# Attention products directly behind the score burst in the middle rounds of a head

## The chip, the cores and the metric
The kernel runs on the 8 cores of one Trainium2 chip. Each core works on 4 of the 32 sequences and the cores exchange nothing. The metric is the device time in microseconds of the slowest core. The profiled execution comes from one run; its span is the time from the first to the last instruction of a core.

## The reference
A transformer layer on x of 32 x 2048 x 1024, in float32 outside the kernel:

```python
x = x + attn(layernorm(x))          # 16 heads of 64, causal: key k is seen by queries q >= k
x = x + ffn(layernorm(x))
# attn: softmax(q k^T / 8) v over each head, then out_w, out_b
# ffn:  s = x Win + bin_;  h = relu(s * W1 + b1);  g = sum_h h * W2 + b2;  out = g Wout + bout
```

## The kernel before
All matmuls take bfloat16 operands. A core does its 4 x 2048 tokens in 16 passes i of 512 tokens, i % 4 being the quarter of a sequence (pass 15 is cut into two half blocks). `plan` writes one list of steps by hand-made rules, and each of the five engines walks that list and issues what concerns it, so the list is the order of the work on every engine.

A head of a pass is cut into rounds of two slots. A slot is one tile of scores of 128 partitions x up to 1024 columns, two key tiles of 128 against the queries of the pass. `slots_of` gives 2, 4, 6, 8 slots for i % 4 = 0, 1, 2, 3, so 1, 2, 3, 4 rounds per head. The last round holds the diagonal and is masked by GpSimd. `Round.first` and `Round.last` mark the ends; a middle round is neither. The steps are:

- "S" of round n: TensorE makes both slots of scores (L702, four pairs or fewer of 64-row matmuls, two at a time in the two halves of the array), ScalarE then takes the exponentials (L902) into `s_probs`, four buffers, of which round n uses two. Before it writes, ScalarE waits for `attended` of round n - 2.
- "A" of round n: TensorE multiplies the probabilities by the values (L725, 16 matmuls of 65 columns in a round that isn't last, 10 in a last one of a full pass), each slot's half when `expd` has its exponential, or `masked` where the slot has a mask. Only for a last round does VectorE follow (reciprocal L824, product L828) and SyncE then transpose ("CT").
- the projections and the feed-forward part: chains of 8 matmuls of 512 columns (L671) of the kinds QK, V, OP, SC, FC, and single matmuls WO (L765). A chain is dealt out in parts of 2 matmuls between the score burst S(n + 1) and the product A(n), as `pace` says, the ratio of TensorE's planned work to ScalarE's. When a chain has ended its bank is evicted by VectorE (L866 adds OP and WO to the row, L794 adds the bias for Q and K, L803 copies V), in some passes by ScalarE.

Scores have two slots of PSUM (psS), and a third where `SLOTS` is 3, which is i % 4 = 3. The third takes the two banks that chains otherwise use, so in those passes all chains go through the one bank psF, and `stop` ends the parts of a round at a chain's end. The first matmul of a chain waits for `free` of its bank. The first matmul of a slot waits for the exponential that used that slot last.

So the order on TensorE is S(n + 1), parts, A(n), S(n + 2), parts, A(n + 1), and so on.

Of the kernel before, what the change touches and what calls it, by code (L numbers as in the profile page):

```python
# [67 lines left out]
def rounds_of(blk, nst):  # L68
    i, t0, nt = blocks(nst)[blk]
    slots = slots_of(i, t0, nt)  # L70
    return [Round(blk, i, t0, nt, h, n == 0, n + 2 == len(slots), slots[n:n + 2])
            for h in range(NH) for n in range(0, len(slots), 2)]
# [199 lines left out]
def round_us(r):  # L272

    even = EVEN[r.i % NG]
    if r.nt < 4:
        streams = sum(max(p[4] for p in s.pieces[k:k + 2]) for s in r.slots for k in range(0, len(s.pieces), 2))
        products = sum(r.t0 + r.nt - p[3] // 128 for s in r.slots for p in s.pieces)
        return 0.19 + streams / 2400, products * 0.029, sum(0.08 + 0.000836 * (s.c1 - s.c0) for s in r.slots)
    if r.last:
        return 0.576, 10 * 0.029, 1.20 + even * 0.642  # L280
    return 0.688, 16 * 0.029, 1.842


def plan(nst):

    out = []

    def add(kind, i, a=0, b=0, c0=0, c1=8):
        out.append(Step(kind, i, a, b, c0, c1))

    def put(tok, c0=0, c1=8):
        kind, st, a, b, _, side = tok
        add(kind, st, a, b, c0, c1)
        if c1 == 8:
            for k in side:
                add(*k)

    for t in range(4):
        add("LX", 0, t)
    for t in range(4):  # L300
        add("LS", 0, 0, t)
        if t % 2:
            add("LR", 0, 0, t // 2)
            for q in (t - 1, t):
                add("LN", 0, 0, q)
                add("T1", 0, q)
    for t in range(2):
        add("LX", 1, t)
    for k in range(2):
        add("QK", 0, 0, k)  # L310
    for t in range(4):
        add("V", 0, t, 0)

    clock, ended_at = 0.0, {}
    flat = [r for b in range(nst + 1) for r in rounds_of(b, nst)]
    add("S", 0, 0)
    n = 0
    for i in range(nst + 2):
        C, H = tokens(i, nst)
        rs = rounds_of(i, nst) if i <= nst else []  # L320
        nc_, nh, at, spent, acted = 0, 0, 0, 0.0, 0.0
        begun = clock
        behind = [flat[min(n + 1 + m, len(flat) - 1)] for m in range(len(rs))]
        work = [round_us(b)[0] + round_us(r)[1] for r, b in zip(rs, behind)]
        exps = [round_us(b)[2] for b in behind]
        pace = (MM_US * (8 * len(C) + len(H)) + sum(work)) / max(1e-9, sum(exps))

        def take_short(forced=False):
            nonlocal nh, spent, clock
            if nh < len(H) and H[nh][4] <= nc_ and (forced or ready(H[nh])):  # L330
                put(H[nh])
                nh += 1
                spent += MM_US
                clock += MM_US
                return True
            return False

        def ready(tok):
            for kind, after, lag in LAGS if i >= nst - 1 else ():
                if tok[0] == kind and clock < ended_at.get((after, tok[1]), -99.0) + lag:  # L340
                    return False
            return True

        def take_part(forced=False):
            nonlocal nc_, at, spent, clock
            if nc_ >= len(C):
                return False
            if not forced and not at and not ready(C[nc_]):
                return False
            clock += PART * MM_US  # L350
            if at + PART == 8:
                ended_at[C[nc_][0], C[nc_][1]] = clock
            put(C[nc_], at, at + PART)
            spent += PART * MM_US
            at += PART
            if at == 8:
                nc_, at = nc_ + 1, 0
            return True

        for m, r in enumerate(rs):  # L360
            spent += work[m]
            acted += exps[m]
            clock = max(clock + work[m], begun + acted - exps[m])
            if n + 1 < len(flat):
                nxt = flat[n + 1]
                while any(c[:4] == ("QK", nxt.i, nxt.h // 2, 1) for c in C[nc_:]):
                    take_part(True)
                add("S", nxt.i, n + 1)
            while any(c[:4] == ("V", r.i, 3, r.h // 8) for c in C[nc_:]):
                take_part(True)  # L370
            short = stop = False
            while spent < pace * acted - PART * MM_US / 2 and not stop:
                if not short and not at and take_short():
                    short = True
                elif not take_part():
                    break
                stop = SLOTS[r.i % NG] == 3 and not at
            add("A", r.i, n)
            if r.last and r.h % 2:
                add("CT", r.blk, r.h // 2)  # L380
            n += 1
        while nc_ < len(C) or nh < len(H):
            if at or not take_short(True):
                take_part(True)
    return out
# [22 lines left out]
def build_program(nseq=NSEQ):  # L408
# [21 lines left out]

    nst = nseq * NG
    steps = plan(nst)
    rounds = [r for b in range(nst + 1) for r in rounds_of(b, nst)]

# [628 lines left out]
```

## Time and profile before
| | |
|---|---|
| median of 3 runs | 1837.25 us |
| lowest and highest | 1835.16 and 1960.96 us |
| span of the profiled execution, slowest core | 1835.9 us |
| spans of the 8 cores | 1823.9 to 1835.9 us |
| TensorE busy | 1677.4 us, 91% |
| ScalarE busy | 1291.7 us, 70% |
| VectorE busy | 803.2 us, 44% |
| mean granted clock of TensorE, core 4 | 0.977 |

The highest of the three runs lies far above the other two, which agree within 0.2%. Busy time of TensorE (PE) is modelled at the matmuls' ends: they overlap, so the starts are what to read. A row of the timeline gives the start, the length until the last end, the engine, line and operation, the tiles, and how many instructions were merged into it; in brackets stands idle time of the engine ahead of it with what ended it.

### The profile page before, as it was taken

Reading aid. Unit: us, or ns where it says so; the run is one execution under the profiler, and the core shown is the slowest. Engines: PE = TensorE matmul, PEld = TensorE weight load, DVE = VectorE, ACT = ScalarE, POOL = GpSimd, SP = SyncE. Lnnn points to the kernel's source line nnn. Section 1 sums busy time; section 2 is a strip of 40 time slices with the busy share of each in tenths; the row PEclk is TensorE's granted clock in tenths of the full one; section 3 lists DMA queues with packets and bytes.
Section 4 is the critical chain, followed back from the end, with each engine's and each line's share of the span. In section 5 each row is a group of like instructions: output and inputs, shape, how many; then the busy total and the mean of one; then the engine's idle time right before and its main releaser. Section 6 shows DMA issues by size and latency. Waiting matters only on the chain.

```text
span 1835.9 us, 40861 instructions; the slowest of 8 cores (1823.9 to 1835.9 us)
## 1 busy us (share of the span) xinstructions
PE 1677.4 (91%) x16002; PEld 835.1 (45%) x16002; DVE 803.2 (44%) x1673; ACT 1291.7 (70%) x1738; POOL 495.5 (27%) x665
## 2 busy tenths in 40 slices
PE   3779999999899999999999999999999999999885
PEld 1334445445444445445444445545544444545542
DVE  2423535444374534354255534544346454433433
ACT  0235687888836688878945688778873768888883
POOL 0222324122142423113133422313114241313211
PEclk8889999999999999999999999999999999999987
DMA  7674545253263636244245734434226454323113
GB/s 148 116 140 117 122 124 111 58 134 82 56 167 94 169 84 151 56 122 102 45 124 117 176 78 131 117 90 116 50 82 163 139 121 124 83 53 110 45 33 128
DMA packets 332558, 196.22 MB, mean 107 GB/s; under 512 B 289295, under 2 KB 305679, under 8 KB 332368
## 3 DMA queue, kind: packets, MB, share of 16 engines
q1 hardware_dynamic: 326912, 184.64, 39.7%
q0 software_dynamic: 4656, 8.92, 3.3%
q8 instruction: 128, 2.10, 0.5%
q14 instruction: 62, 0.51, 0.1%
q10 hardware_dynamic: 800, 0.05, 0.0%
HBM read 85.00 MB, written 33.55 MB: 65 GB/s over the span
## 4 chain that ended last, share of the span: by engine, by line
PE 65%; ACT 10%; DVE 7%; SPq 6%; DMA 6%; issue 5%; POOL 1%; DVEq 0%; ACTq 0%; POOLq 0%
PE psS L671 21%; PE psF L671 20%; PE psS L702 12%; PE psO L725 11%; ACT s_probs L902 7%; SPq L651 3%; ACT s_ct L916 3%; DVE s_xln L853 2%; DVE s_st L839 2%; DMA s_xl<-x 1%; DMA s_xr<-x 1%; DMA s_xlnT<-s_xln 1%; DMA s_wv<-wv_r 1%; SPq L625 1%; PE psS L765 1%
## 5 line engine op out<-in xcount | busy, mean ns | idle before, releaser
L902 ACT ACTIVATE s_probs<-psS 128x1024 bf16<-128x1024 f32 (+2 forms) x1280 | 1065.6, 899 | 402.2 <-PE psS L702 398.3
L976 POOL TENSOR_TENSOR s_probs<-s_probs,s_tril 128x256 bf16<-128x256 bf16 x512 | 338.4, 680 | 1252.3 <-ACT s_probs L902 1251.9
L725 PEld LDWEIGHTS psO<-s_v,s_probs 128*128 128x128 bf16 x8704 | 351.4, 98 | 183.9 <-issue 40.1
L725 PE MATMUL psO<-s_v,s_probs 128*128 128x65 bf16 x8704 | 374.7, 194 | 26.2 <-DVE s_combn L828 20.2
L702 PE MATMUL psS<-s_qx,s_k 64*128 64x512 bf16 (+2 forms) x1392 | 357.1, 337 | 19.1 <-ACT s_probs L902 18.7
L702 PE MATMUL psS<-s_q,s_k 64*128 64x512 bf16 (+2 forms) x1392 | 357.1, 337 | 18.1 <-ACT s_probs L902 10.3
L671 PE MATMUL psF<-s_xlnT,s_wqk 128*128 128x512 bf16 x984 | 255.2, 388 | 27.9 <-DMA s_xlnT<-s_xln 25.4
L671 PE MATMUL psS<-s_xlnT,s_wqk 128*128 128x512 bf16 x1064 | 268.1, 384 | 4.0 <-DMA s_wqk<-wqk_p 4.0
L824 DVE RECIPROCAL s_rc<-psO 128x4 f32<-128x4 f32 (+1 forms) x272 | 47.1, 173 | 333.7 <-PE psO L725 332.4
L671 PEld LDWEIGHTS psS<-s_xlnT,s_wqk 128*128 128x128 bf16 x1064 | 95.2, 98 | 144.4 <-issue 48.3
L671 PEld LDWEIGHTS psF<-s_xlnT,s_wqk 128*128 128x128 bf16 x984 | 85.9, 99 | 163.0 <-issue 69.7
L985 POOL TENSOR_TENSOR s_xr<-s_xr,s_ob 128x512 f32<-128x512 f32 x124 | 143.0, 1172 | 19.5 <-DMA s_xr<-x 19.5
L671 PE MATMUL psS<-s_wv,s_xlnT 128*128 128x512 bf16 x536 | 133.4, 386 | 8.2 <-DMA s_wv<-wv_r 8.2
L671 PE MATMUL psF<-s_wv,s_xlnT 128*128 128x512 bf16 x488 | 127.5, 388 | 11.8 <-DMA s_xlnT<-s_xln 10.7
L671 PE MATMUL psF<-s_ow,s_ct 128*128 128x512 bf16 x496 | 129.0, 385 | 0.1
L866 DVE TENSOR_TENSOR s_xr<-psF,s_xr 128x512 f32<-128x512 f32 x124 | 85.2, 687 | 98.2 <-PE psF L671 71.4
L671 PE MATMUL psS<-s_ow,s_ct 128*128 128x512 bf16 x528 | 127.7, 380 | 0.0
L866 DVE TENSOR_TENSOR s_xr<-psS,s_xr 128x512 f32<-128x512 f32 x124 | 84.5, 684 | 79.7 <-PE psS L671 44.4
L916 ACT ACTIVATE s_ct<-s_xln,s_b,s_w 128x512 bf16<-128x512 f32 (+1 forms) x136 | 99.6, 795 | 26.3 <-DVE s_xln L873 26.3
L828 DVE TENSOR_TENSOR s_combn<-psO,s_rc 128x256 bf16<-128x256 f32 (+1 forms) x272 | 111.2, 409 | 9.4
L702 PEld LDWEIGHTS psS<-s_qx,s_k 64*128 64x128 bf16 x1392 | 89.2, 94 | 49.5 <-ACT s_probs L902 29.7
L702 PEld LDWEIGHTS psS<-s_q,s_k 64*128 64x128 bf16 x1392 | 89.2, 94 | 48.7 <-ACT s_probs L902 19.4
(71 smaller groups left out, 1024.4 us busy)
## 6 DMA issues: line engine op xcount, KB each, us to landing
s_xl<-x SPq DMA_DIRECT2D x64, 512.0 KB, 4.7
s_xr<-x SPq DMA_DIRECT2D x64, 512.0 KB, 5.3
out<-s_xr SPq DMA_DIRECT2D x62, 512.0 KB, 3.1
s_qx<-s_q SPq DMA_DIRECT2D x256, 64.0 KB, 2.0
s_k<-s_kst SPq DMA_DIRECT2D x512, 32.0 KB, 1.9
s_wqk<-wqk_p POOLq DMA_DIRECT2D x8, 512.0 KB, 7.8
s_ct<-s_combn SPq DMA_TRANSPOSE x136, 2.4
s_wv<-wv_r POOLq DMA_DIRECT2D x4, 512.0 KB, 7.1
```

What stands on the lines that cost most here:

```text
L651: e.dma_start(dst[64 * par:64 * par + 64, :, hd, :], src[64 * hd:64 * hd + 64, :, par, :]).then_inc(k_in[u], 16)
L671: mm = e.matmul(psF[f][0:rows, 0:mv.shape[-1]], lhs(c), mv, start=c == 0, stop=c == 7, skip_group_check=True)
L702: mm = e.matmul(psS[:, o:o + nq], s_k[lo:lo + 64, ko:ko + 128], q[lo:lo + 64, u * QB + q0:u * QB + q0 + nq], start=True, stop=True, skip_g ...
L725: mm = e.matmul(psO[:, k * 65:(k + 1) * 65], P[:, o:o + 128], s_v[:, (kt * NH + r.h) * 65:(kt * NH + r.h + 1) * 65], start=opening, stop=r ...
L824: w.on(e.reciprocal(rc, ov[:, :, 64:65]), attended, a + 1).then_inc(recipd, 1)
L828: w.on(e.tensor_tensor(dst, ov[:, :, 0:64], rc.broadcast_to([128, nt, 64]), ALU.mult), recipd, head + 1).then_inc(normed, 1)
L839: e.bn_stats(s_st[a][:, b * 12 + h * 6:b * 12 + h * 6 + 6], src[:, h * 512:(h + 1) * 512]).then_inc(stat[a], 1)
L866: w.on(e.tensor_tensor(xr, psF[bank[key]], xr, ALU.add), *filled(key)).then_inc(free[bank[key]], 1)
L902: w.on(e.activation(s_probs[(a % 2) * 2 + j][:, c0:c1], psS[:, o + c0:o + c1], AF.Exp, bias=0.0, scale=0.125), scored, 2 * a + j + 1).then ...
L916: e.activation(s_ct[i % 2][:, a * QB + tk.start:a * QB + tk.stop], s_s[i][:, tk], AF.Relu, bias=s_b1[:, a:a + 1], scale=s_w1[:, a:a + 1]). ...
L976: w.on(e.tensor_tensor(dg, dg, tri, ALU.mult), expd, 2 * a + j + 1).then_inc(masked, 1)
L985: e.tensor_tensor(x, x, s_ob[:, c], ALU.add).then_inc(biased, 1)
```

## The change
In a middle round the "A" step is put right behind the "S" step of the next round (and behind V parts that the round itself needs), in front of the parts. In first and last rounds, and where a head has only one or two rounds, it stays behind the parts.

```diff
             while any(c[:4] == ("V", r.i, 3, r.h // 8) for c in C[nc_:]):
                 take_part(True)
+            early = not r.last and not r.first
+            if early:
+                add("A", r.i, n)
             short = stop = False
             while spent < pace * acted - PART * MM_US / 2 and not stop:
...
                 stop = SLOTS[r.i % NG] == 3 and not at
-            add("A", r.i, n)
+            if not early:
+                add("A", r.i, n)
```

## Rows read from the trace of the kernel before

**Rows 1.** Spans and mean granted TensorE clock of the two dies.
```profile
die 0 (median of its cores): 1827.2 us, clock 0.979
die 1 (median of its cores): 1830.0 us, clock 0.979
```

**Rows 2.** The page, part 1: busy us, share of the span, instructions.
```profile
PE 1677.4 (91%) x16002; PEld 835.1 (45%) x16002; DVE 803.2 (44%) x1673; ACT 1291.7 (70%) x1738; POOL 495.5 (27%) x665
```

**Rows 3.** Busy time by window (length, engines, clock, DMA): passes 2 and 3.
```profile
258.00:373.00 115.00, 112.14 (x1149) 56.84 (x1148) 52.59 (x107) 93.37 (x120) 30.07 (x40) 1.00 0.44 107
373.00:512.00 139.00, 131.16 (x1468) 67.67 (x1467) 56.99 (x113) 118.60 (x146) 31.16 (x42) 0.99 0.34 87
```

**Rows 4.** Instructions grouped by line, pass 3: busy, mean ns, idle before and releaser.
```profile
L902 ACT ACTIVATE s_probs<-psS 128x1024 bf16<-128x1024 f32 (+2 forms) x130 | 112.8, 948 | 18.1 <-PE psS L702 17.6
```

**Rows 5.** Timeline of TensorE, head 4 of pass 3, rounds 113 to 115.
```profile
410.11 0.38 PE L702 MATMUL psS<-s_q,s_k 64*128 64x512 bf16 x1
...
412.73 0.61 PE L671 MATMUL psF<-s_ow,s_ct 128*128 128x512 bf16 x2
413.17 0.64 PE L725 MATMUL psO<-s_v,s_probs 128*128 128x65 bf16 x16
413.75 0.39 PE L702 MATMUL psS<-s_qx,s_k 64*128 64x512 bf16 x1
...
413.98 0.38 PE L702 MATMUL psS<-s_qx,s_k 64*128 64x512 bf16 x1
...
414.29 1.90 PE L671 MATMUL psF<-s_ow,s_ct 128*128 128x512 bf16 x8
```

**Rows 6.** The same, pass 2: the one place with attention, part, scores.
```profile
259.41 0.47 PE L725 MATMUL psO<-s_v,s_probs 128*128 128x65 bf16 x10
259.72 0.38 PE L765 MATMUL psS<-s_wout,s_g 65*128 65x512 bf16 x1
260.03 0.39 PE L702 MATMUL psS<-s_q,s_k 64*128 64x512 bf16 x1
```

**Rows 7.** The end of the kernel: a window's clock, then TensorE's timeline there.
```profile
1775.00:1779.00 4.00, 4.00 (x39) 2.19 (x37) 0.46 (x2) 3.73 (x5) 0.67 (x1) 0.50 0.00 0
1775.73 0.42 PE L702 MATMUL psS<-s_qx,s_k 64*128 64x256 bf16 x1
...
1776.08 1.06 PE L725 MATMUL psO<-s_v,s_probs 128*128 128x65 bf16 x16
...
1777.69 0.42 PE L702 MATMUL psS<-s_q,s_k 64*128 64x256 bf16 x1
...
1778.04 0.61 PE L671 MATMUL psF<-s_ct,s_fmat 128*128 128x512 bf16 x1
```

**Rows 8.** Timeline of VectorE behind the chain that ends in round 114.
```profile
413.37 0.69 DVE L866 TENSOR_TENSOR s_xr<-psF,s_xr 128x512 f32<-128x512 f32 x1 [1.35 <-PE psF L671]
```

**Rows 9.** Timeline of TensorE, rounds 115 and 116: a chain that waits.
```profile
415.81 0.38 PE L671 MATMUL psF<-s_ow,s_ct 128*128 128x512 bf16 x1
...
417.00 0.60 PE L671 MATMUL psF<-s_ow,s_ct 128*128 128x512 bf16 x2
```

**Rows 10.** Timelines of VectorE and TensorE, heads 13 and 14 of pass 3.
```profile
489.62 0.75 DVE L794 TENSOR_SCALAR s_q<-psF,s_bqk 128x512 bf16<-128x512 f32 x1 [2.47 <-PE psF L671]
...
493.13 0.64 DVE L866 TENSOR_TENSOR s_xr<-psF,s_xr 128x512 f32<-128x512 f32 x1
493.92 0.59 PE L765 MATMUL psF<-s_wout,s_g 65*128 65x512 bf16 x1 [2.01 <-DVE s_xr L866]
```

**Rows 11.** Timeline of TensorE, a burst of pass 2 behind ScalarE.
```profile
339.98 0.28 PE L702 MATMUL psS<-s_qx,s_k 64*128 64x256 bf16 x1 [0.53 <-ACT s_probs L902]
```

**Rows 12.** Timelines of ScalarE (round 113) and TensorE (head 11) in pass 3.
```profile
408.76 1.94 ACT L902 ACTIVATE s_probs<-psS 128x1024 bf16<-128x1024 f32 x2 [0.31 <-PE psS L702]
473.85 0.39 PE L702 MATMUL psS<-s_q,s_k 64*128 64x512 bf16 x1 [0.89 <-ACT s_probs L902]
```

**Rows 13.** Timeline of TensorE, head 14 of pass 3: a product behind a mask.
```profile
501.93 0.27 PE L725 MATMUL psO<-s_v,s_probs 128*128 128x65 bf16 x3 [0.24 <-POOL s_probs L976]
```

## The prediction
> **What bounds the kernel now.** I read the page first, then the spans of the cores, then the busy times of the two kinds of pass that the edit touches, and last the instructions of TensorE in order of time. In the page the reader should see that TensorE is busy for 1677.4 of 1835.9 us and ScalarE for 1291.7 [rows 2]; the two dies are within 3 us of each other at the same clock [rows 1], so the profiled execution is a normal one. The edit acts on rounds that are neither first nor last in their head. A head has `len(slots)/2` rounds, which is 1, 2, 3, 4 for i % 4 = 0, 1, 2, 3 and 2 in the two half blocks of pass 15. So there are 16 such rounds in each of the passes 2, 6, 10, 14 and 32 in each of 3, 7, 11: 64 + 96 = 160. In pass 2 TensorE is busy for 112 of 115 us and ScalarE for 93; in pass 3 for 131 of 139 us, and ScalarE for 119 [rows 3]. TensorE is the bound in both, and in pass 3 ScalarE is close behind it: its exponentials wait there for scores for only 17.6 us in all [rows 4]. What counts is therefore time in which TensorE stands still, and a new standstill is made good only where it would have waited anyway.
>
> **What moves, and what does not.** Only TensorE reads an "A" step of a middle round: VectorE and SyncE act on the last round of a head, ScalarE and GpSimd on none. No DMA, eviction, exponential or mask is added or dropped, and `spent`, `clock` and the banks come out the same, as an "A" step enters none of these sums. Per middle round 16 weight loads and 16 matmuls of L725 change places with 1 to 8 matmuls of L671 or L765. The exponentials of round n+2 wait for `attended`, that is for A(n), but their scores S(n+2) stand behind A(n) on TensorE in both orders, so an earlier A(n) lets no exponential start earlier. I see nothing that the edit could speed up on ScalarE.
>
> **Term 1, the seams.** Old order, by the starts in [rows 5]: last score pair to part 0.31 (413.98 to 414.29), part to attention 0.22 (412.73 + 0.22 to 413.17), attention to the next scores 0.58 (413.17 to 413.75). The new order has three other seams. Attention to part: 259.41 to 259.72 is 0.31 for ten matmuls of 0.03, so nothing is added; part to scores: 259.72 to 260.03 is 0.31 [rows 6]. So 16 matmuls take 0.48 to 0.49, and the sum is 0.31 + 0.22 + 0.58 = 1.11 for the old and s + 0.49 + 0.31 for the new, where s is scores to attention. At full clock no row shows s. At a granted clock of 0.50 it is 0.35 (1775.73 to 1776.08) where scores to a chain part is 0.35 too (1777.69 to 1778.04) [rows 7]. I take s = 0.31 as for a part, and the term is 0. Bounds: s could be as low as the streaming time, 0.217 (the step in a chain: 8 matmuls take 1.90 [rows 5], the last of them 0.38 [rows 9], so 1.52 / 7), 160 x -0.09 = -15 us; from above I allow the half clock's 0.35, 160 x 0.04 = +6 us.
>
> **Term 2, the bank of the chains in passes 3, 7, 11.** There the third pair of score banks is in use, so every chain goes to the one bank psF and cannot open before the eviction of the chain before it is over; `stop` ends a round's parts at a chain's end for that reason. The cover is what stands between the two chains. Before, it was A and S: in [rows 5] the chain's last matmul starts at 412.95 (412.73 + 0.22) and the next chain opens at 414.29, 1.34 later. VectorE's eviction starts 0.42 after that last matmul, at 413.37, and takes 0.69 [rows 8]. How early could the chain have opened? [rows 9] has a round that does wait: last matmul 415.81, chain opens at 417.00, 1.19 later. With the change A(n) no longer stands between a chain that ends in the second middle round and one that opens in the last round. The cover is part to scores 0.31, the burst 0.23 (413.75 to 413.98) and scores to part 0.31, together 0.85. New standstill: 1.19 - 0.85 = 0.34. For a Q or K chain the eviction takes 0.75 (489.62 [rows 10]), so 0.40. From the first to a middle round, and from middle to middle, A stays in between (2 A and S, or S and A), so no wait comes there. By the order that `plan` gives, the chain closes in the second middle round and another opens in the last one in heads 2, 3, 4, 8, 9, 13 and 14 of each of these passes. For heads 2 to 4 and 8, 9: 3 x 0.34 + 2 x 0.40 = 1.8 us; head 14 (one WO matmul behind another) 0.34; head 13 falls into the wait of term 4. Sum 2.2 us a pass, 6.5 us in three. From below it is 0 only if TensorE waits for ScalarE right behind; from above head 13 counts too, 7.6.
>
> **Term 3, the attention product waits for its own probabilities.** In passes 2, 6, 10, 14 the score burst in front of A(n) has already waited for the same exponential (0.53 of wait ahead of 339.98 [rows 11]), so nothing new. In 3, 7, 11 with three score slots the second half of S(n+1) waits only for exponential (n,0), and A(n) also needs (n,1), which ends one exponential later. The second half of A(n) would start 0.31 + 8 x 0.03 = 0.54 behind the second score pair. Example, round 113: pair at 410.11 [rows 5], so 410.65; its exponentials (the two from 408.76 for 1.94) end at 410.70 [rows 12], and TensorE follows an end by about 0.06: 0.11 of wait. Six such rounds a pass cost 0.10 to 0.15 while TensorE sets the pace: 0.8. Where the score pair itself waits for ScalarE (0.89 ahead of 473.85 [rows 12]) the following A has 0.25 to 0.38 to wait, in seven middle rounds a pass. There ScalarE sets the pace, and TensorE has waits of this kind to give, so I count 0.4 of the 2.4. Sum 1.2 a pass, 3.6 in three; from above 3.2 a pass, 9.6; from below 0.
> Behind a waiting A stand ready chain parts, and they wait with it: at 501.93 TensorE stands for 0.24 for a mask with score matmuls behind it that wait for nothing [rows 13]. The Trainium skill says the same in "TensorE: Matmul & The Clock Gate", part 3 (The mechanism): matmuls run in strict order, only weight loads are pulled ahead. If ready matmuls could pass, this term would be 0 and the time 1845.
>
> **Term 4, one chain of VectorE.** In head 13 the chain QK(u=4) is 8 matmuls in a middle round. VectorE then runs without a gap from its eviction at 489.62 over the statistics of a new tile to the eviction of WO at 493.13, and TensorE stands for 2.01 until 493.92 [rows 10]. What comes before that chain's end moves this point one for one: A(n), 0.49, plus its own wait, up to 0.38, so 0.5 to 0.87; I take 0.8 a pass, 2.4 in three. If VectorE has a slack that the rows don't show, 0.
>
> **Sum.** 0 + 6.5 + 3.6 + 2.4 = 12.5 us on a span of 1835.9. Less about 0.5 for a chain that opens in a middle round and waited before: 12. The median shown, 1837.25, is 1.4 above the span: forecast 1837 + 12 = 1849 us.
>
> **Rivals.**
> A, the forecast: the cover of the bank is lost and the waits add up, 1842 to 1858. Chance 0.67.
> B, it is absorbed: a stall of TensorE lets ScalarE catch up and later waits for it shrink by as much. For it speaks the wait of 0.89 in head 11; against it that the chains of heads 2 to 9 run with no such wait, and that ScalarE idles for scores 17.6 us in this pass. What is left is half of term 2, about 3 us: 1836 to 1841, at 1840. Chance 0.22.
> C, not slower: s is the bare 0.217. Then term 1 is -15, and with the other terms at 12.5 the time is 1835, from 1822 with them at 0. It decides from s below 0.31 - 12.5/160 = 0.23. Against it: [rows 7] has no difference between attention and part behind a burst. The Trainium skill, "TensorEngine Tiling (Array Packing)", Key Properties, has TensorE drained at a change of the tiling mode; the score matmuls use 64 rows and A 128, so by that page s keeps its 0.09. Chance 0.06.
> D, slower by over 2%: in passes 3, 7, 11 the stalls shift TensorE so that every middle round is late at its exponential as in head 11. Then all 96 wait 0.38, 36.5 us, and with terms 2 and 4 it is 45: 1882. It decides from about 0.29 a round. For it: the 0.38 exists already where ScalarE leads; against it: ScalarE has 20 us a pass in hand. Chance 0.05.
>
> **Numbers.** 2% is 37 us, about what a measurement of this kernel can tell from no change. The range is 1839 to 1859. Its upper end is the bounds of the terms together, 7.6 + 9.6 + 2.6 (term 4 at 0.87) = 20, of which the terms reach their ends together less than wholly, and 2 for s; its lower end takes in the upper two thirds of B. Left out are the rest of B (0.08), C (0.06) and D (0.05). Faster by over 2% would need more than C's whole price, 0.01; slower by over 2% is D, 0.05; within 2% 0.94.
>
> **What would show it.** In passes 3, 7, 11 the openings of chains in last rounds stand 1.19 to 1.25 behind the old chain's last matmul instead of 0.85, with VectorE as releaser; A(n) splits after its eighth matmul, with ScalarE as releaser; passes 2, 6, 10, 14 keep their length within 0.5 us, passes 3, 7, 11 grow by 4 us each. The first A behind a burst starts 0.31 behind the last score pair. The forecast is wrong if passes 3, 7, 11 keep their length, if s is not 0.31, or if passes 2, 6, 10, 14 change.

## The result, and the profile after
The changed kernel takes 1851.95 us (median of 4 runs, 1850.07 to 1856.46). The ratio to the kernel before is 1.0092 with a 95% interval of 1.0073 to 1.0111: slower by 17 us (13 to 20), inside 2% but clear of no change. Some executions of the kernel before and of the experiments take some per cent longer with a lower clock on one die or both; they are left out of all ratios and of all medians from here on, so that the kernel before has 1836.2 us (two runs).

Where it went is read by pass. A burst is the row of score matmuls of one "S" step. From the timeline of TensorE I took the start of the first burst of each pass; the table gives the distance to that of the next pass, the median of the eight cores, in us.

| passes | before | after | difference |
|---|---|---|---|
| 2, 6, 10 | 114.65, 114.47, 114.47 | 114.96, 114.96, 114.96 | +0.3, +0.5, +0.5 |
| 14 | 113.64 | 114.62 | +1.0 |
| 3, 7, 11 | 136.60, 136.65, 136.63 | 141.22, 141.28, 141.15 | +4.6, +4.6, +4.5 |
| 5, 9, 13 (no middle round) | 98.48, 99.31, 99.98 | 98.47, 99.31, 99.85 | 0.0, 0.0, -0.1 |

The seven passes with middle rounds give 13.8 + 2.3 = 16 us, which is the whole loss. The first passes and those with i % 4 = 0 scatter by one or two us from run to run and die to die and are not read.

Busy time by window as in [rows 3] (length; busy time and instructions of PE, PEld, DVE, ACT, POOL; clock; DMA). The windows there are cut to whole microseconds and run past the end of pass 3. Cut at the bursts on core 4, pass 3 of the kernel before and of the changed kernel are:
```profile
371.81:508.22 136.41, 128.57 (x1449) 66.25 (x1447) 55.74 (x110) 117.72 (x144) 29.18 (x39) 0.99 0.35 88
370.92:512.94 142.02, 131.26 (x1448) 63.26 (x1448) 54.88 (x110) 117.83 (x144) 28.98 (x39) 0.98 0.33 86
```
The work is the same (ScalarE 117.7 and 117.8 us), and the pass is 5.6 us longer on this core. TensorE stands still for 10.8 us of it instead of 7.8. Its busy time grows by 2.7, where the granted clock is 0.98 instead of 0.99 and a short wait inside a product is not counted as idle.
By chance round 114 of core 4 starts at 409.88 in both traces, so that the timeline of TensorE in the changed kernel stands beside [rows 5]:
```profile
410.11 0.38 PE L706 MATMUL psS<-s_qx,s_k 64*128 64x512 bf16 x1
410.41 0.74 PE L729 MATMUL psO<-s_v,s_probs 128*128 128x65 bf16 x16
411.00 1.46 PE L675 MATMUL psF<-s_ow,s_ct 128*128 128x512 bf16 x6
412.39 0.39 PE L706 MATMUL psS<-s_q,s_k 64*128 64x512 bf16 x1
...
412.81 0.65 PE L729 MATMUL psO<-s_v,s_probs 128*128 128x65 bf16 x16
413.30 0.60 PE L675 MATMUL psF<-s_ow,s_ct 128*128 128x512 bf16 x2
413.83 0.39 PE L706 MATMUL psS<-s_qx,s_k 64*128 64x512 bf16 x1
...
414.06 0.38 PE L706 MATMUL psS<-s_qx,s_k 64*128 64x512 bf16 x1
414.69 0.82 PE L675 MATMUL psF<-s_ow,s_ct 128*128 128x512 bf16 x3 [0.25 <-DVE s_xr L870]
```
Three things can be seen. Scores to attention is 0.30 (410.11 to 410.41), as scores to a chain was. The product of 16 takes 0.59 to the next part (410.41 to 411.00) where without a wait it takes 0.49 (412.81 to 413.30): it has waited 0.1 for its second exponential. And the chain's last matmul starts at 413.52, the burst behind it at 413.83, and the next chain opens at 414.69 with VectorE as releaser, 1.17 behind that last matmul; unhindered it would have opened at 414.37. That is the lost cover of the bank, 0.32.

Waits of TensorE in pass 3, by releaser (total us, times, longest). The waits for ScalarE ahead of attention products (psO) are new; the kernel before has none in this pass.
```profile
PE psF L769 <- DVE s_xr L870: 3.5, 3, 2.2
PE psS L706 <- ACT s_probs L906: 2.2, 3, 1.5
...
PE psO L729 <- ACT s_probs L906: 1.1, 5, 0.3
PE psF L675 <- DVE s_xr L870: 0.7, 3, 0.2
```

What the prediction does not have is in head 10. There the chain SC is dealt out (s = x Win + bin_, the first step of the feed-forward part); VectorE copies its result and ScalarE makes the relus from it (L916, in the changed kernel L920). Timelines of the kernel before, ScalarE and TensorE:
```profile
462.01 1.52 ACT L916 ACTIVATE s_ct<-s_xln,s_b,s_w 128x512 bf16<-128x512 f32 x2 [0.68 <-DVE s_xln L873]
...
464.38 0.39 PE L702 MATMUL psS<-s_qx,s_k 64*128 64x512 bf16 x1 [1.00 <-ACT s_probs L902]
```
and of the changed kernel, VectorE, ScalarE and TensorE:
```profile
463.34 0.75 DVE L877 TENSOR_SCALAR s_xln<-psF,s_bin 128x512 f32<-128x512 f32 x1 [2.73 <-PE psF L675]
464.19 0.81 ACT L920 ACTIVATE s_ct<-s_xln,s_b,s_w 128x512 bf16<-128x512 f32 x1 [1.25 <-DVE s_xln L877]
466.56 0.39 PE L706 MATMUL psS<-s_qx,s_k 64*128 64x512 bf16 x1 [1.48 <-ACT s_probs L906]
```
SC lies in a middle round. It ends one attention product later, VectorE copies it later, and ScalarE, whose queue has the first two relus in front of the next exponentials, stands for 1.25 instead of 0.68 us. The scores behind then wait 1.48 instead of 1.00.

Set against each other round by round (distance of the bursts, after minus before, median of the cores and of passes 3, 7, 11), the 4.6 us are the following. Medians don't add up exactly: the rows sum to 4.7.

| heads of passes 3, 7, 11 | us |
|---|---|
| 2, 3, 4, 8, 9: last rounds in which a chain opens | 0.38 + 0.32 + 0.32 + 0.38 + 0.32 = 1.72 |
| 1, 4, 6, 7, 9, 10: middle rounds where TensorE sets the pace | 0.18 + 0.09 + 0.20 + 0.18 + 0.08 + 0.09 = 0.82 |
| 11, 12: middle rounds where ScalarE sets the pace | 0.35 - 0.34 + 0.35 + 0.11 = 0.47 |
| 13: middle and last rounds | 0.22 + 0.24 + 0.45 = 0.91 |
| 10: behind SC | 0.48 |
| 7 (first round), 14 | 0.08 + 0.03 + 0.22 = 0.33 |

In passes 2, 6, 10 the only round that differs is the one behind SC in head 10, by 0.48. Pass 14 has that and 0.48 more in the first round of head 7. There it is VectorE whose work comes late. Timelines of VectorE and TensorE in the kernel before (the burst of the middle round of head 6 is at 1593.33) and in the changed kernel (1604.04):
```profile
1594.40 0.69 DVE L866 TENSOR_TENSOR s_xr<-psS,s_xr 128x512 f32<-128x512 f32 x1 [2.44 <-PE psS L671]
...
1599.25 0.42 DVE L828 TENSOR_TENSOR s_combn<-psO,s_rc 128x256 bf16<-128x256 f32 x1
...
1599.82 0.65 PE L725 MATMUL psO<-s_v,s_probs 128*128 128x65 bf16 x16
```
```profile
1605.59 0.69 DVE L870 TENSOR_TENSOR s_xr<-psS,s_xr 128x512 f32<-128x512 f32 x1 [2.91 <-PE psS L675]
...
1610.42 0.42 DVE L832 TENSOR_TENSOR s_combn<-psO,s_rc 128x256 bf16<-128x256 f32 x1
...
1610.99 0.65 PE L729 MATMUL psO<-s_v,s_probs 128*128 128x65 bf16 x16 [0.40 <-DVE s_combn L832]
```
An OP chain ends in that middle round. Its eviction starts 1.07 behind the burst before and 1.55 after the change. From there VectorE works through a string of statistics and evictions almost without a gap to the product of the last round of head 6 (s_combn), which frees the bank psO, and the first attention product of head 7 waits 0.40 for that.

### The profile page after: what moved, and what is told of

It is laid out like the page before. It is cut to its first block, busy times and chain, and to the rows that moved or that the text cites. A ratio compares the mean times of both kernels' runs of the same rounds, so it can differ in the third digit from the quotient of the medians.

```text
span 1850.9 us, 40861 instructions; the slowest of 8 cores (1835.9 to 1850.9 us)
## 1 busy us (share of the span) xinstructions
PE 1685.7 (91%) x16002; PEld 817.8 (44%) x16002; DVE 799.9 (43%) x1673; ACT 1292.1 (70%) x1738; POOL 494.6 (27%) x665
## 4 chain that ended last, share of the span: by engine, by line
PE 64%; ACT 11%; DVE 8%; issue 6%; SPq 5%; DMA 5%; POOL 1%; DVEq 0%; ACTq 0%; POOLq 0%
PE psS L675 20%; PE psF L675 19%; PE psS L706 12%; PE psO L729 12%; ACT s_probs L906 7%; ACT s_ct L920 3%; SPq L655 3%; DVE s_xln L857 2%; DVE s_st L843 2%; DMA s_xlnT<-s_xln 1%; DVE s_xr L870 1%; DMA s_xr<-x 1%; DMA s_xl<-x 1%; DMA s_wv<-wv_r 1%; PE psS L769 1%
## 5 line engine op out<-in xcount | busy, mean ns | idle before, releaser
L729 PEld LDWEIGHTS psO<-s_v,s_probs 128*128 128x128 bf16 x8704 | 341.5, 98 | 203.6 <-issue 89.8
L729 PE MATMUL psO<-s_v,s_probs 128*128 128x65 bf16 x8704 | 382.2, 195 | 27.5 <-DVE s_combn L832 18.2
L920 ACT ACTIVATE s_ct<-s_xln,s_b,s_w 128x512 bf16<-128x512 f32 (+1 forms) x136 | 99.6, 794 | 29.6 <-DVE s_xln L877 29.6
```

Of the source, the lines that this page charges most:

```text
L729: mm = e.matmul(psO[:, k * 65:(k + 1) * 65], P[:, o:o + 128], s_v[:, (kt * NH + r.h) * 65:(kt * NH + r.h + 1) * 65], start=opening, stop=r ...
L920: e.activation(s_ct[i % 2][:, a * QB + tk.start:a * QB + tk.stop], s_s[i][:, tk], AF.Relu, bias=s_b1[:, a:a + 1], scale=s_w1[:, a:a + 1]). ...
```

## The experiments
The theory: an attention product in front of the parts costs nothing by itself; what it costs is the cover that it takes away (of the bank between two chains, and of the second exponential) and the lateness of a chain on whose eviction ScalarE or a string of work of VectorE hangs. The first rival is a price of the seams, 0.03 us in every middle round, which would also give 0.49 in passes 2, 6, 10, 14. The experiments ran on three chips, and each ratio is to the kernel before on the same chip: 1834.2 us in runs 1 to 4, 1835.8 in runs 5 to 8, 1837.1 in runs 9 and 10.

**1. Without the round that holds SC.**
```diff
-            early = not r.last and not r.first
+            early = not r.last and not r.first and C[min(nc_, len(C) - 1)][0] != "SC"
```


> The change in all middle rounds but the one in which the score projection (SC) is dealt out, one round of the 16 in passes 2, 6, 10, 14 and one of the 32 in 3, 7, 11; there the attention product stays behind the parts. In the changed kernel passes 2, 6, 10, 14 are longer by 0.49 us and passes 3, 7, 11 by 4.6. Relu theory: moving SC back by one attention product (0.49) makes VectorE's copy, the relus on ScalarE behind it and the exponentials behind those late, in a stretch where ScalarE sets the pace. Then with this kernel passes 2, 6, 10, 14 keep their old length (0.0) and passes 3, 7, 11 grow by 4.1 instead of 4.6; the whole by 12.5 instead of 15.8. Seam theory: every middle round pays 0.03 us for the new seams of row modes (16 x 0.03 = 0.49). Then passes 2, 6, 10, 14 grow by 0.46 and passes 3, 7, 11 by 4.6; the whole by 15.6.


Measured: 1847.07 us, ratio 1.0064 (1.0042 to 1.0086), 12.8 us over the kernel before where 12.5 was expected. Passes 6 and 10: +0.01 and +0.01, pass 14 +0.49 (its head 7, which I had not expected); passes 7 and 11 +4.0 and +3.9. Pass 3 has +5.0: up to head 13 its rounds are those of passes 7 and 11 to the hundredth, and the rest lies in head 14, behind a long wait (last section). ScalarE's wait ahead of the first relu in pass 3 is back at its old size, and so is TensorE's behind it (timelines of this kernel, ScalarE and TensorE):
```profile
451.69 1.52 ACT L920 ACTIVATE s_ct<-s_xln,s_b,s_w 128x512 bf16<-128x512 f32 x2 [0.68 <-DVE s_xln L877]
...
454.06 0.39 PE L706 MATMUL psS<-s_qx,s_k 64*128 64x512 bf16 x1 [1.01 <-ACT s_probs L906]
```
Fifteen middle rounds per pass in the new order cost 0.01 us together. The seam theory has fallen, and one round with SC makes the whole loss of passes 2, 6 and 10.

**2. Only the passes with two score slots.**
```diff
+            early = not r.last and not r.first and r.i % NG == 2
```


> The change in passes 2, 6, 10, 14 alone, where scores have two slots and chains three banks. All theories: these four passes grow by 0.49 each as in the changed kernel, the others stay, the whole grows by 2.0 us (0.1%, not apart from 0 by the times). If passes 3, 7, 11 move too, passes are not independent and the reading by pass is wrong.


Measured: 1837.61 us, ratio 1.0016 (0.9997 to 1.0034). Passes 6 and 10: +0.49 and +0.48, 14: +0.98; passes 3, 7, 11: +0.1, -0.9, -0.3. The last three should be 0. They show how far a pass moves by chance, and by round all of it lies in head 14, behind the long wait of the last section.

**3. The product cut in halves.** In a middle round the first slot's 8 matmuls stand behind the burst, the second slot's behind the parts.
```diff
             if early:
-                add("A", r.i, n)
+                add("A", r.i, n, 1)
...
-            if not early:
-                add("A", r.i, n)
+            add("A", r.i, n, 2 if early else 0)
```
```diff
-                    for j in range(2):
+                    for j in ((0, 1), (0,), (1,))[b]:
...
-                    mm.then_inc(attended, 1)
+                    if b != 1:
+                        mm.then_inc(attended, 1)
```


> In middle rounds the product of the first slot (8 matmuls) stands directly behind the burst, that of the second slot behind the parts as before. Term 3 of the prediction (the second half waits for its exponential) must vanish, since the parts are in front of it again. Term 2 (the bank) must shrink to 1.19 - 0.31 less: cover part to attention 0.22 + 8 x 0.03 + seam 0.13 + burst 0.23 + 0.31 = 1.1, so 0.09 to 0.15 per chain instead of 0.34 to 0.40, 0.6 a pass. Relu theory: SC is late by 8 matmuls, 0.24 instead of 0.49, so passes 2, 6, 10, 14 grow by 0.24. Head 13: 0.4 instead of 0.9. Sum: passes 3, 7, 11 grow by 1.2 to 1.5 each, the whole by 5 us. Seam theory: one seam more per round and none fewer, so passes 2, 6, 10, 14 grow by 0.5 or more, and passes 3, 7, 11 by 2 to 2.5, the whole by 9. If term 3 were not a wait for the second exponential but a cost of the position itself, the six rounds of 0.08 to 0.20 would keep it.


Measured: 1838.62 us, ratio 1.0018 (1.0007 to 1.0029), 4.4 us over the kernel before. Passes 3, 7, 11: +1.1, +0.8, +1.1; passes 6 and 10: +0.24 each. By round: none of the six middle rounds of term 3 differs by 0.02 or more; the five openings in last rounds cost 0.14, 0.07, 0.08, 0.13, 0.07 instead of 0.38, 0.32, 0.32, 0.38, 0.32; SC costs 0.24, as does head 7 of pass 14; head 13 costs 0.21, half of what I expected. The round beside [rows 5] in this kernel's timeline of TensorE:
```profile
408.78 0.59 PE L674 MATMUL psF<-s_ow,s_ct 128*128 128x512 bf16 x2
409.21 0.40 PE L728 MATMUL psO<-s_v,s_probs 128*128 128x65 bf16 x8
409.54 0.39 PE L705 MATMUL psS<-s_qx,s_k 64*128 64x512 bf16 x1
...
410.15 1.68 PE L674 MATMUL psF<-s_ow,s_ct 128*128 128x512 bf16 x7
```
Last matmul at 409.00, opening at 410.15: 1.15, against 1.17 in the changed kernel. The distance is VectorE's and is the same; the 8 matmuls now stand in it. This is the run that settles terms 2 and 3, each by its own rounds.

**4. The first rounds too.**
```diff
+            early = not r.last
```


> The attention product directly behind the burst also in first rounds of a head (passes 1 to 3 of each sequence and the two half blocks), where it has to wait for VectorE to have read the product of the head before (reciprocal 0.17 and product 0.42 us, starting about 0.3 behind the last round's product). Cover theory (parts in front of A are what hides the engines behind it): the product of the last round ends, the burst takes about 0.65, VectorE is done after about 1.1, so each first round waits 0.4 to 0.5 us: 16 heads x 11 full passes with a first round x 0.45 = 79 us on top of the 16, and in the half blocks some more: 1925 to 1940 us, slower by 5%. Slack theory (TensorE can give way): under 1870.


Measured: 1957.09 us, ratio 1.0662 (1.0637 to 1.0687). The whole kernel's waits of TensorE, one row, on the slowest core:
```profile
PE psO L729 <- DVE s_combn L832: 125.1, 184, 4.7
```
In the kernel before, this releaser held TensorE for 20.2 us in 24 waits on the slowest core. 0.45 is what most first rounds of pass 5 and its like lost, 0.34 most of those of pass 6. But I had counted 0.45 for all, and some in passes 1, 5, 9, 13 lose 0.84 to 3.0. There VectorE has evictions or statistics in front of the reciprocal: in head 5 of pass 5, core 4, the product waits 2.44, and VectorE goes from an eviction at 651.30 over statistics and another eviction to the reciprocal at 653.89. So the loss is 121 us by the ratio, and not the 95 that I had counted or the 1940 us at the top of my range. The parts in front of A are the cover of what VectorE does at a head's end.

**5 and 6. One of the two middle rounds alone.**
```diff
+            early = not r.last and not r.first and not flat[n + 1].last
```


> The change in the first of the two middle rounds of a head alone (passes 3, 7, 11; passes 2, 6, 10, 14 have one middle round, which counts as the second and stays). Term 2, the bank, must be 0, since the last round follows a round in the old order. Term 3 stays in the rounds of heads 4, 9, 10, 11, 12, 13 that were first middle ones: 0.09 + 0.08 + 0.09, and 0.35 each in heads 11 and 12, 0.22 in head 13, of which head 11's is given back (-0.34). SC is a first middle round: 0.48. Passes 3, 7, 11 grow by 1.2 to 1.6, the whole by 4 us. If what head 2, 3, 4, 8, 9 lose were a loss of the middle rounds and not of the cover between two chains, half of that 1.7 would be here: 2.2 a pass.


Measured: 1847.63 us, ratio 1.0065 (1.0050 to 1.0080). Passes 2, 6, 10, 14 keep their length within 0.01 (the first of them within 0.2), passes 3, 7, 11 grow by 3.6, 2.3 and 3.7, not by 1.4. My expectation was wrong. The bank's cover had only been looked for ahead of last rounds. Here the old order in the second middle round puts its parts directly behind a burst that follows the parts of the first: a bare burst between two chains, at another place. Timeline of TensorE of this kernel, head 5:
```profile
416.11 1.03 PE L675 MATMUL psF<-s_ow,s_ct 128*128 128x512 bf16 x4
417.07 0.39 PE L706 MATMUL psS<-s_qx,s_k 64*128 64x512 bf16 x1
...
417.92 0.82 PE L675 MATMUL psF<-s_ow,s_ct 128*128 128x512 bf16 x3 [0.36 <-DVE s_xr L870]
```
Seven of the sixteen second middle rounds lose 0.42 to 0.49 that way. One of them is the round behind SC: there TensorE waits 0.42 for the bank, and the wait behind the relus stays at its old 1.00, so the 0.48 that I had expected through ScalarE did not come on top. The rule stands (cover between two chains is what is between them), the count of places was mine and wrong.
```diff
+            early = not r.last and not r.first and flat[n + 1].last and r.i % NG == 3
```


> The complement: the change in the second middle round alone, in passes 3, 7, 11. Term 2 whole: 0.38 + 0.32 + 0.32 + 0.38 + 0.32 = 1.72 and what follows from it in heads 13 and 14 (0.24 + 0.45 + 0.2), and term 3 of rounds 102, 122, 126: 0.18 + 0.20 + 0.18. Passes 3, 7, 11 grow by 3.0 to 3.4, passes 2, 6, 10, 14 stay (0.0). The two halves of the change together should give the 4.6 within 0.3; if they give clearly more or less, the losses are not local and the sum by rounds is a coincidence.


Measured: 1848.28 us, ratio 1.0070 (1.0055 to 1.0085); passes 3, 7, 11: +3.3, +4.0, +3.6, passes 6, 10, 14 within 0.01. By round, the openings cost 0.38, 0.32, 0.32, 0.38, 0.32 and the three waits for the exponential 0.19, 0.20, 0.18, as in the changed kernel. The two runs together exceed the 4.6 of the whole by some 2.2 a pass, where I had expected 0.3 at most. By my own words the losses are then not local, and that is so: what a round loses hangs on where its neighbour has its product. With both middle rounds early, A stands between their chains again, and the seven rounds of run 5 lose nothing. The sum by rounds is right for the order in which it was measured and can't be carried to another.

**7 and 8. The relus one chain later, in the old order and in the new.**
```diff
-            after(sc + (j // 2 if has_n else 0), ("RE", epi, j, 0))
+            after(sc + (1 + j // 2 if has_n else 0), ("RE", epi, j, 0))
```


> The kernel before with one edit: the eight relus on ScalarE (RE) are handed out one chain later in the list, so that exponentials stand between SC's copy by VectorE and the first relu. In the kernel before ScalarE stands still for 0.68 us ahead of the first relu of a pass and TensorE for 1.0 behind it in head 10. Relu theory: that standstill goes; passes 2, 3, 6, 7, 10, 11, 14 are shorter by about 0.5 to 0.7 each, the whole by 3 to 6 us (0.2 to 0.3%). Rival: ScalarE has the same sum of work in the stretch and the relus collide with the chain FC, which needs them one chain sooner now; then the passes keep their length within 0.2 or grow.

> The changed kernel with the same edit. Relu theory: the 0.48 that head 10 lost to the move goes with the wait it came through, so against the kernel before with that edit passes 2, 6, 10, 14 differ by 0.0 to 0.1 instead of 0.49, and passes 3, 7, 11 by 4.1 instead of 4.6. Seam theory or any cost of the order itself: the difference stays 0.49.


Measured: in the old order 1843.74 us, ratio 1.0043 (1.0027 to 1.0060): slower. Passes 6, 10, 14 are shorter by 0.3, but passes 4, 8, 12 longer by 4.6, 3.7 and 4.7: with a single round per head the next chain comes much later, and the chain behind the relus then stands for them (TensorE's waits for s_ct from ScalarE are 10.2 us in all instead of 3.8, each on the run's slowest core). In the new order 1855.24 us, ratio 1.0109 (1.0086 to 1.0132). The two runs together show the way of the loss: against run 7, passes 6 and 10 differ by 0.02 instead of 0.49, and in passes 3, 7, 11 the round behind SC no longer differs at all. With the relus out of that place, a late SC costs nothing there. Passes 3, 7, 11 differ by 3.4, 3.8 and 3.3 instead of the 4.1 expected, as the last round of head 12 gives back 0.46. That the standstill as such could be had for a gain was half true: 1.2 us are won in head 10 and 1.2 lost in head 12.

**9 and 10. VectorE's string in front of the eviction of WO.** Run 9 has the old order with the relus later only in passes with i % 4 of 2 and 3, and the second statistics step of passes 3, 7, 11 one chain later; run 10 has the new order and only the latter.
```diff
-            after(sc + (j // 2 if has_n else 0), ("RE", epi, j, 0))
+            after(sc + ((i % NG > 1) + j // 2 if has_n else 0), ("RE", epi, j, 0))
```
```diff
-        after(at, ("LS", st, 0, 0), ("LS", st, 0, 1))
+        after(at, ("LS", st, 0, 0))
+        after(at + (i % NG == 3), ("LS", st, 0, 1))
```


> The kernel before, attention products where they were, with two edits on what this study found in it: the relus one chain later only in passes with i % 4 of 2 and 3 (where that gained 0.30 and 0.2 us a pass; in passes 4, 8, 12 it lost 4 and is left out), and in passes 3, 7, 11 the second of two statistics steps of VectorE behind the next chain, so that it no longer stands in front of the eviction of WO, for which TensorE waits 2.0 us. Expected: passes 3, 7, 11 shorter by 1.2 to 1.6, passes 2, 6, 10, 14 by 0.3; the whole by 5 to 6 us, 0.3%: 1831. Rival: the 2.0 only moves to the next chain's eviction, since VectorE has the same work in the same heads; then passes 3, 7, 11 are shorter by 0.2 alone and the whole by 2.

> The changed kernel with the second edit alone. If term 4 is what the trace says (VectorE's string of work starts late by what stands in front of the QK chain's end), what head 13 lost (0.24 and 0.45 us in its second middle and last rounds) still comes to be, but the wait of 2.0 behind it shrinks by 1.2 to 1.5, so passes 3, 7, 11 are shorter than in the changed kernel by 1.2 to 1.5 each and the whole by 4. If the point in head 14 isn't VectorE's string but something that moves with TensorE's order, nothing changes.


Measured: run 9 takes 1826.1 us, ratio 0.9932 (0.9908 to 0.9956), faster than both kernels. Passes 3, 7, 11 are shorter by 3.1 each, twice what I expected, passes 6, 10, 14 by 0.3. Run 10: 1845.15 us, ratio 1.0033 (1.0012 to 1.0054), 8.0 us over the kernel before, where the changed kernel was 15.8 over; passes 3, 7, 11 at 138.9, that is 2.3 shorter than there. Head 14 in run 9, timelines of VectorE and TensorE, beside [rows 10]:
```profile
476.74 0.75 DVE L795 TENSOR_SCALAR s_q<-psF,s_bqk 128x512 bf16<-128x512 f32 x1 [2.40 <-PE psF L672]
...
478.84 0.64 DVE L867 TENSOR_TENSOR s_xr<-psF,s_xr 128x512 f32<-128x512 f32 x1
...
479.63 0.38 PE L766 MATMUL psF<-s_wout,s_g 65*128 65x512 bf16 x1 [0.61 <-DVE s_xr L867]
```
The wait of 2.01 is 0.61, so 1.4 are explained, and the later relus give 0.37 by round. The rest is the clock, in the last section. In run 10 the wait is 0.77 instead of 2.17, again 1.4 less, and head 13 keeps its loss.

## Why the prediction was right or wrong
- **Direction and place.** Slower, mostly by losses in passes 3, 7, 11: so it came. Forecast 12 us, measured 15.8 between the medians (1851.95 against 1836.2) and 16 by the sum of the passes.
- **The step that failed.** The sum has nothing for a chain that ends one attention product later and on whose end another engine waits. Term 4 asks this for one chain; for all others it was put at nothing, and "passes 2, 6, 10, 14 keep their length within 0.5" was argued from TensorE's own waits. By round, passes 2, 6, 10 grew by 0.48 to 0.49, and pass 14 by 0.98. I had named ScalarE's queue only for exponentials and not asked which chain ScalarE itself waits for. SC through VectorE to the relus costs 0.48 in each of the seven passes, 3.4 us, shown by runs 1, 3 and 8. OP through VectorE's string to a first round costs 0.48 once in pass 14, read from the timelines and halved in run 3. With both the sum is 15.9. That this meets the measured time so well is in part luck, as the errors in the other terms below cancel.
- **Term 1**, 0: right. Scores to attention is 0.30; 15 rounds in the new order cost 0.01 us together in passes 6 and 10 of run 1. Rival C falls with it.
- **Term 2**: for the five heads 1.8 forecast, 1.72 measured; run 3 moved it in the size that the cover gives (0.07 to 0.14 left). In head 14 the wait came and cost nothing. Its last round has, in the changed kernel:
```profile
506.12 0.38 PE L769 MATMUL psF<-s_wout,s_g 65*128 65x512 bf16 x1 [0.34 <-DVE s_xr L870]
506.33 0.58 PE L729 MATMUL psO<-s_v,s_probs 128*128 128x65 bf16 x10
```
The 0.34 is the forecast size. In the kernel before the product of this round stood 0.24 for its mask [rows 13]; behind the new wait the mask is all but ready (the ten matmuls take 0.58, against 0.47 in [rows 6]), and the round's length differs by less than 0.02. So 1.0 of the 6.5 us was lost in a wait that existed. The 0.5 us taken off for a chain that waited before are 0.02 a pass.
- **Term 3**: the six rounds at 0.8, measured 0.82, though single rounds lie at 0.08 to 0.20 and not at 0.10 to 0.15, so only the sum fits. Where ScalarE sets the pace 0.4 was forecast for seven rounds. Heads 11 and 12 give 0.47 in three rounds, of which head 11 gave back its own 0.35 but for 0.01, as the argument for it says, and the first middle round of head 13 gives 0.22.
- **Term 4**: 0.8 forecast. TensorE in the kernel before and in the changed one, from the burst of the second middle round of head 13 on, beside [rows 10]:
```profile
486.91 0.39 PE L702 MATMUL psS<-s_qx,s_k 64*128 64x512 bf16 x1
...
487.69 1.90 PE L671 MATMUL psF<-s_xlnT,s_wqk 128*128 128x512 bf16 x8
```
```profile
489.76 0.39 PE L706 MATMUL psS<-s_qx,s_k 64*128 64x512 bf16 x1
...
491.28 1.89 PE L675 MATMUL psF<-s_xlnT,s_wqk 128*128 128x512 bf16 x8
...
494.11 0.38 PE L769 MATMUL psF<-s_wout,s_g 65*128 65x512 bf16 x1 [0.40 <-DVE s_q L798]
...
497.50 0.59 PE L769 MATMUL psF<-s_wout,s_g 65*128 65x512 bf16 x1 [2.17 <-DVE s_xr L870]
```
From the burst to the Q chain is 0.78 before (486.91 to 487.69) and 1.52 after, 0.74 more. From the burst to the WO matmul behind VectorE's string is 7.01 before (486.91 to 493.92) and 7.74 after, 0.73 more. So this point moved one for one with the chain, as forecast. The wait of 0.40 for the bank in between (the eviction of Q) takes its share of these 0.73: as the string sets the end, the wait behind it would be longer by as much without it. The other 0.22 of head 13's 0.91 is a wait of the kind of term 3. Run 10 ties the wait of 2.17 to VectorE's statistics.
- **Rival B**, absorption, holds in head 11, in the last round of head 14 and a little in head 12; **D** did not come: only where ScalarE leads does the product wait 0.35.
- **Ready parts behind a waiting product**: in the changed kernel's timeline of TensorE the second half of a product waits 0.17 for its exponential, and the parts behind it start after it. They could have started before: in the kernel before a part of four matmuls starts at 469.23, 0.33 behind the last score pair of the same burst. So term 3 is a cost. The strict order of matmuls that the prediction cites from the Trainium skill ("TensorE: Matmul & The Clock Gate", part 3) agrees with this row.
```profile
471.40 0.42 PE L729 MATMUL psO<-s_v,s_probs 128*128 128x65 bf16 x8
471.99 0.42 PE L729 MATMUL psO<-s_v,s_probs 128*128 128x65 bf16 x8 [0.17 <-ACT s_probs L906]
472.25 1.03 PE L675 MATMUL psF<-s_wv,s_xlnT 128*128 128x512 bf16 x4
```
- **In the experiments** I was wrong on run 4's size, on run 5 (for the reason given there), on the sum of runs 5 and 6, on the gain of run 7, on 0.3 to 0.8 us a pass in run 8, and on half of the gain of runs 9 and 10.

## What to carry to other kernels
Work that waits for nothing earns its place between two steps that depend on each other through another engine. Before moving a step, list each such pair (a chain and the next chain in its bank, an exponential and its product, the last product of a head and the first of the next). Note what stands between the two, and price it. Do so for the new neighbours too, since a move that uncovers one pair can cover or uncover another. Then go down the queues of the other engines and ask which of the moved chains they stop for: on a kernel with TensorE as the bound, the missed 3.9 of 16 us came by way of ScalarE and VectorE.

## What the runs showed of the hardware that I had not expected
The wait of 2.0 us in head 14 mostly costs more than itself. Windows of the kernel before (columns as above): around the wait, then behind it, then later.
```profile
492.00:494.00 2.00, 0.09 (x1) 0.10 (x1) 1.93 (x6) 2.00 (x3) 0.00 (x0) 0.97 0.13 33
494.00:497.40 3.40, 3.40 (x24) 1.46 (x24) 1.01 (x2) 1.52 (x3) 0.00 (x0) 0.51 0.83 52
497.40:500.00 2.60, 2.57 (x32) 1.36 (x30) 0.75 (x1) 1.04 (x2) 0.00 (x0) 1.00 0.49 190
```
TensorE had one matmul in two us, and then the granted clock was at its lower level of 1.2 GHz (0.51 of the full 2.4) for 3.4 us of full work. It is not so each time. The kernel before passes this place 24 times (8 cores, passes 3, 7, 11). In 19 of them the clock falls behind the wait, and the round with the wait and the one behind it together take 1.1 to 1.7 us more than in the other five, once 2.8. In the five the round behind takes 2.85 us. The changed kernel has the lower level 19 times too. In run 9, where TensorE stood for 0.61 there, the clock stays up all 24 times and each round behind takes 2.85; in run 10, with 0.77, it falls 3 times. Run 9, core 4:
```profile
478.00:481.00 3.00, 2.22 (x36) 1.17 (x33) 2.65 (x7) 3.00 (x4) 0.00 (x0) 1.00 0.17 44
```
By round, run 9 is 1.74 us shorter where the wait was and 1.08 in the round behind it, 2.8 together; run 10 against the changed kernel has 1.40 and 1.56, 3.0 together. The wait itself is 1.4 shorter in both. So about 1.4 to 1.6 us of the gain in each of these passes is the clock. The same chance moves passes 3, 7, 11 from run to run. The Trainium skill ("TensorE: Matmul & The Clock Gate", part 1) has the clock fall after idleness and return with work; these rows agree, with the five exceptions.
